# Nine changes of placement in an eight-sequence attention and routed-expert kernel

### Which function is being tuned?

```python
x = L0_attn_x                                   # (8, 512, 128)
x = x + attn(layernorm(x))
x = x + ffn(layernorm(x))

def attn(x):                                    # 16 heads of 8 (q, k) and 32 (v)
    Q, K, V = heads(x), heads(x @ Wk + bk), heads(x @ Wv + bv)
    o = softmax(Q K^T + causal) V
    return x + gelu(o, approximate=False) @ Wf + bf

def ffn(x):                                     # 8 heads of 64, 8 experts
    q, k = heads(x @ w_q), heads(x @ w_k)
    gates = sigmoid(x @ w_gate)                 # per token, head and expert
    sel = argmax(gates, axis=-1)
    gm = one_hot(sel) * gates
    values = einsum('bhne,ehdk,bnd->bhnk', gm, value_experts, x)
    out = softmax(q k^T / 8, causal) values
    out = einsum('bhne,ehkd,bhnk->bhnd', gm, output_experts, out)
    return out.sum(heads)
```

### What does the change do?

- Banks: the next x transposed goes to bank 7, its keys to bank 6, the four V tiles to banks 2, 3, 6 and 0. Banks 6 and 7 are those of attention's outputs (`ps_o`), and waits are added for it. q, k and expert values of layer F take banks 0 to 3 in turn in one common order (`FRONT`), in which the later q and k stand further apart among the values.
- The first two score units of layer A, and their exponentials, stand among the last maxima of group 2.
- The last ten operands of output experts instead of the last eight are left for the end of attention A and the turn, eight of them in `kept`, which lies on the memory of `s1k`; 8 instead of 10 products stand in attention A.
- The load of the next x, its statistics (VectorE, now step 44 of attention A) and its normalisation (GpSimd, now before the deviation of layer F) come earlier, with buffers of their own for both norms; the transposition comes at expert value 28; `xh` and `xl` are made apart from q's parts.
- The negation of group 1 of layer F stands at the start of its attention, the rows of group 3 one step later in the DMA order; the transposed maxima of group 0 come at value 27 instead of 25.
- For the last sequence 16 instead of 8 products stand in attention F.

```diff
-BANK = {("F", "xT", 0): 0, ("F", "gate", 0): 4, ("F", "gmT", 0): 4, ("A", "xT", 0): 0, ("A", "K", 0): 0,
+BANK = {("F", "xT", 0): 0, ("F", "gate", 0): 4, ("F", "gmT", 0): 4, ("A", "xT", 0): 7, ("A", "K", 0): 6,
         ("F", "acc", 0): 1, ("F", "out", 0): 5, ("A", "W", 0): 4}
-BANK.update({("F", "qk", u): u % 4 for u in range(8)})
-BANK.update({("F", "moe1", u): u % 4 for u in range(T * E)})
 BANK.update({(k, "T", g): 0 for k in "AF" for g in range(GROUPS)})
-BANK.update({("A", "V", t): 2 + t % 2 for t in range(T)})
+BANK.update({("A", "V", t): (2, 3, 6, 0)[t] for t in range(T)})
...
-VALUES_AT = {p: range(*r) for p, r in enumerate(((0, 0), (0, 12), (12, 22), (22, T * E)))}
-
-
-
-NEGATE_AT, TRANSPOSE_AT, COPY_AT = 23, 25, 25
+FRONT = [("qk", u) for u in range(4)] + [("moe1", n) for n in range(12)]
+for u, values in ((4, (12, 14)), (5, (14, 22)), (6, (22, 24)), (7, (24, T * E))):
+    FRONT += [("qk", u)] + [("moe1", n) for n in range(*values)]
+BANK.update({("F", *step): n % 4 for n, step in enumerate(FRONT)})
+
+
+
+NEGATE_AT, TRANSPOSE_AT, COPY_AT = 23, 27, 27
...
-TURN = E
+TURN = E + 2
...
+SCORES_AT = 10
...
-OUTPUTS = place([("F", UNITS["F"], 14, OUTPUTS_F), ("pre", STAGES * HG["A"], 0, OUTPUTS_PRE), ("A", 3 * STAGES * HG["A"], 0, 10)])
+OUTPUTS = place([("F", UNITS["F"], 14, OUTPUTS_F), ("pre", STAGES * HG["A"], 0, OUTPUTS_PRE), ("A", 3 * STAGES * HG["A"], 0, 8)])
...
-NEXT_AT = 7
+NEXT_AT, NEXT_X_AT = 44, 28
 HOTS_AT = {4: (0, 1), 17: (2,), 23: (3,)}
+
+
+OUTPUTS_LAST = {("F", u): [] for u in range(UNITS["F"])}
+for m in range(2 * E):
+    OUTPUTS_LAST["F", (14 + m // 2) if m < E else (18 + 3 * (m - E) // 4)].append(m)
+
+
+def placed(f):
+
+    return OUTPUTS if f + 1 < B else OUTPUTS_LAST
...
-        s1q, s1k = sb("s1q", [P, 8, S], F32R), sb("s1k", [P, 8, S], F32R)
+        s1q = sb("s1q", [P, 8, S], F32R)
+        with nc.sbuf_tensor("s1k", [P, 8, S], F32R) as s1k:
+            pass
+        kept = sb("kept", [P, 8, S])
...
-            kept = {24: xn["F"], 28: x_sb, 29: xn["A"]}
-            if u in kept:
-                return kept[u][:].rearrange("p t d -> p (t d)")
-            return masked[:, u - 25] if 25 <= u < 28 else at[:, u % 2]
+            return kept[:, u - 24] if u >= 24 else at[:, u % 2]
...
-        ps_m = [bank("ps_m0"), bank("ps_m1")] + ps_exp + ps_max
+        ps_m = [bank("ps_m0"), bank("ps_m1")] + ps_exp + ps_max + ps_o
...
+                if at_used.count(f - 1, T * E):
+                    sp.wait_ge(at_used.sem, at_used.count(f - 1, T * E))
...
-                if a + 1 < B and a == 0:
-                    sp.wait_ge(resid.sem, resid.count(a, 2))
-                    sp.dma_start(x_sb[:], x[a + 1].rearrange("(t p) d -> p t d", p=P)).then_inc(x_in.sem, 16)
                 for g in range(GROUPS):
                     maxima_rows("A", a, g)
+                    if g == 1 and a + 1 < B:
+                        sp.wait_ge(resid.sem, resid.count(a, 2))
+                        sp.dma_start(x_sb[:], x[a + 1].rearrange("(t p) d -> p t d", p=P)).then_inc(x_in.sem, 16)
...
-                    if g < 2:
-                        maxima_rows("F", f, 2 + g)
                     if g == 0:
+                        maxima_rows("F", f, 2)
                         sp.wait_ge(parts_out["k"].sem, parts_out["k"].count(f + 1, 16 * PARTS))
                     restack_k(g)
+                    if g == 1:
+                        maxima_rows("F", f, 3)
...
+                    pe.wait_ge(sums_out["F"].sem, sums_out["F"].count(a - 1, 3))
...
-                for u in range(8):
+                for kind, u in FRONT:
+                    if kind == "moe1":
+                        expert_value(f, u)
+                        if u == 11:
+                            gates_transposed(f)
+                        continue
                     wh, wl = ((wq_h, wq_l), (wkf_h, wkf_l))[u % 2]
                     c = slice(u // 2 * P, u // 2 * P + P)
                     dst = free("F", "qk", u, (qk_lo, f, u + 1))
                     mm3(dst[:], wh[:, c], wl[:, c], xh[:], xl[:]).then_inc(qk_ready.sem, 1)
                     if u == 0 and f > 0:
                         outputs_end(f - 1)
-                    if u % 2 == 1:
-                        expert_values(f, u // 2)
-                    if u == 3:
-                        gates_transposed(f)
-
-            def expert_values(f, pair):
-                for n in VALUES_AT[pair]:
+
+            def expert_value(f, n):
+                if True:
                     t, e = VALUES[n]
                     r = slice(t * P, t * P + P)
                     dst = free("F", "moe1", n, (based, f, t + 1) if e == 0 else (chosen, f, choices(n + 1)))
                     mm3(dst[:], xh[:, r], xl[:, r], ve_h[:, e], ve_l[:, e]).then_inc(moe1_ready.sem, 1)
                     if n == TRANSPOSE_AT:
                         maxima_transposed("F", f, 0)
+                    if n == NEXT_X_AT and f + 1 < B:
+                        transposed("A", f + 1)
...
+                        if b + 1 < B:
+                            pe.wait_ge(kf.sem, kf.count(b + 1, 1))
                     else:
                         pe.wait_ge(gelu_done.sem, gelu_done.count(b, 1 + T))
+                        if b + 1 < B:
+                            pe.wait_ge(q_r.sem, q_r.count(b + 1, 1))
+                            pe.wait_ge(xl_done["A"].sem, xl_done["A"].count(b + 1, 1))
...
+                        if g == 2 and n == SCORES_AT:
+                            rows_arrived(a, 0)
+                            score_unit("A", a, 0, 0, 0)
+                            score_unit("A", a, 0, 0, 1)
...
-                if f + 1 < B:
-                    transposed("A", f + 1)
...
-            for u in range(E - 1, T * E):
+            for u in range(2 * E - 1, T * E):
...
+                        if g == 2 and n == SCORES_AT:
+                            weights(k, b, 0, 0)
+                            weights(k, b, 0, 1)
...
-                    logs(k, b, 1)
                     for sent in pair_sent:
                         act.wait_ge(sent.sem, sent.count(b, 2 * 16 * SENDS))
                     act.wait_ge(rows_copied.sem, rows_copied.count(b, 4 * COPIES))
                     if b + 1 < B:
                         q_part0(b + 1)
+                    logs(k, b, 1)
+                    if b + 1 < B:
+                        act.wait_ge(moe1_ready.sem, moe1_ready.count(b, T * E))
+                        x_high("A", b + 1)
...
+                if b + 1 < B:
+                    inverse_deviation("A", b + 1)
+                    normalise_next(b)
                 inverse_deviation("F", b)
                 for p in range(4):
                     copy_rows(b, p)
-                    if p == 1 and b + 1 < B:
-                        inverse_deviation("A", b + 1)
-                        normalise_next(b)
...
-                elif u < 24 or u >= 30:
-                    dve.wait_ge(at_used.sem, at_used.count(f, (u if u < 24 else u - 6) - 1))
-                elif u == 24 and f + 1 < B:
-                    dve.wait_ge(den_done["A"].sem, den_done["A"].count(f + 1, UNITS["A"]))
-                    dve.wait_ge(resid.sem, resid.count(f + 1, 2))
+                elif u < 24:
+                    dve.wait_ge(at_used.sem, at_used.count(f, u - 1))
                 elif u == 24:
-                    dve.wait_ge(den_done["F"].sem, den_done["F"].count(f, UNITS["F"]))
+                    dve.wait_ge(s_ready["F"].sem, s_ready["F"].count(f, UNITS["F"]))
...
+                            if a + 1 < B and u == NEXT_AT:
+                                dve.wait_ge(x_in.sem, x_in.count(a + 1, 16))
+                                statistics("A", a + 1, x_sb)
...
+                    x_low("A", f + 1)
                     q_rest(f + 1)
+                negate("F", f, 1)
...
-                            if m == 1 and g + 1 < GROUPS:
+                            if m == 1 and 1 <= g and g + 1 < GROUPS:
...
-            for u in range(E, T * E):
+            for u in range(2 * E, T * E):
...
```

More of the change, by code:

```diff
@@ L203, in build @@
         mt_f = sb("mt_f", [16, 2, P])
-        st = sb("st", [P, T, 6])
-        mv = sb("mv", [P, T, 2])
-        veps, rstd = sb("veps", [P, T]), sb("rstd", [P, T])
+        st = {k: sb(f"st{k}", [P, T, 6]) for k in "AF"}
+        mv = {k: sb(f"mv{k}", [P, T, 2]) for k in "AF"}
+        veps, rstd = ({k: sb(f"{n}{k}", [P, T]) for k in "AF"} for n in ("veps", "rstd"))
         gmax, wmax = sb("gmax", [P, T * 8]), sb("wmax", [P, T * 8])
@@ L400, in layer_a @@
                     sp.dma_start(oe_sb[:], oe.rearrange("p (c d) -> p c d", d=D)).then_inc(oe_in.sem, 16)
[L402 to L407, removed]
             def store(f):
@@ L446, in _ @@
                 one_rows(b)
-                next_x(b)
                 if b > 0:
@@ L457, in _ @@
             mm = nc.tensor.matmul
-            banks = [None] * 6
+            banks = [None] * 8
             def mm3(dst, lh, ll, rh, rl):
@@ L651, in outputs @@
```

(81 more changed lines are left out.)

### What did one profiled run look like?

How to read it: one execution, slowest core, us unless ns; L and a number is a source line. 1 busy time by engine, 2 the same in 40 slices (tenths; PEclk the granted TensorE clock), 3 DMA queues, 4 the chain that set the end, 5 groups by cost and what they waited for, 6 DMA issues and landing times.

```text
span 1292.6 us, 19886 instructions
## 1 busy us (share of the span) xinstructions
PE 1124.5 (87%) x5720; PEld 625.1 (48%) x5720; DVE 866.5 (67%) x2691; ACT 966.5 (75%) x2663; POOL 360.2 (28%) x460
## 2 busy tenths in 40 slices
PE   2687898998889998899989989899888998889998
PEld 1125643466434654357443564346643475435753
DVE  4735866577664967758676586658776486775845
ACT  3885788857886778966888578886788677896660
POOL 1023313232132512333232331323213251233210
PEclk7588999999999999999999999999998999999999
DMA  6211141022300323003320214102330032300220
GB/s 191 67 67 37 48 116 37 4 66 81 91 13 7 80 86 81 2 15 71 98 70 2 52 47 117 37 4 66 83 93 10 4 83 86 82 3 8 70 50 25
DMA packets 43645, 72.72 MB, mean 56 GB/s; under 512 B 9664, under 2 KB 25408, under 8 KB 43216
## 3 DMA queue, kind: packets, MB, share of 16 engines
q1 hardware_dynamic: 38416, 54.67, 15.5%
q10 hardware_dynamic: 5120, 16.78, 5.1%
HBM read 45.34 MB, written 8.80 MB: 42 GB/s over the span
## 4 chain that ended last, share of the span: by engine, by line
PE 48%; ACT 26%; DVE 11%; issue 6%; DMA 3%; POOL 2%; SPq 1%; ACTq 1%; DVEq 0%; POOLq 0%
ACT masked L860 15%; PE ps_m L649 9%; PE ps_o L637 8%; ACT pt L929 8%; PE ps_exp L550 3%; PE ps_exp L462 3%; PE ps_max L550 3%; DVE masked L1217 3%; PE ps_exp L464 2%; PE ps_exp L463 2%; PE ps_max L746 2%; DVE pt L1379 2%; PE ps_m L462 2%; PE ps_exp L552 2%; PE ps_m L464 2%
## 5 line engine op out<-in xcount | busy, mean ns | idle before, releaser
L1217 DVE CUSTOM_DVE_ANT_0 masked<-ps_max,mask 128x512 f32<-128x512 f32 (+3 forms) x768 | 352.7, 486 | 194.1 <-PE ps_max L550 108.7
L860 ACT ACTIVATE masked<-masked,low 128x512 f32<-128x512 f32 (+3 forms) x768 | 422.8, 553 | 51.9 <-DVE low L1217 49.0
L929 ACT ACTIVATE pt<-ps_exp 128x384 f32<-128x384 f32 (+1 forms) x480 | 240.7, 520 | 73.8 <-PE ps_exp L550 32.8
L1090 POOL TENSOR_SCALAR_AFFINE_SELECT pt<-pt 128x512 f32<-128x512 f32 (+2 forms) x192 | 139.0, 724 | 535.5 <-ACT pt L929 535.5
L649 PE MATMUL ps_m<-at,oe_sb 128*128 128x512 f32 x416 | 214.9, 605 | 0.1
L637 PE MATMUL ps_o<-pt,val 128*32 128x128 f32 (+6 forms) x1536 | 180.3, 450 | 10.8 <-POOL pt L1090 10.7
L550 PE MATMUL ps_max<-s2k,s1q 72*128 72x512 bf16 (+3 forms) x512 | 131.5, 319 | 36.2 <-DVE low L1217 19.7
L860 ACT ACTIVATION_READ_ACCUMULATOR masked<-masked,low 128x1 f32 x768 | 146.3, 191 | 0.0
L1268 DVE TENSOR_TENSOR at<-osb,hots 128x512 f32<-128x512 f32 x166 | 119.0, 721 | 17.9 <-PE ps_m L649 17.9
L550 PE MATMUL ps_exp<-s1q,s2k 75*128 75x384 bf16 (+3 forms) x384 | 98.6, 311 | 32.2 <-ACT pt L929 30.5
L550 PEld LDWEIGHTS ps_max<-s2k,s1q 72*128 72x128 bf16 x512 | 45.9, 99 | 137.4 <-DVE low L1217 78.7
(11 more groups left out here) (172 smaller groups left out, 1931.4 us busy)
## 6 DMA issues: line engine op xcount, KB each, us to landing
hots<-hot_d ACTq DMA_DIRECT2D x64, 256.0 KB, 4.8
s1q<-parts_q SPq DMA_DIRECT2D x96, 96.0 KB
s2k<-parts_k SPq DMA_DIRECT2D x96, 96.0 KB
s1q<-pt SPq DMA_DIRECT2D x64, 128.0 KB, 2.3
s1k<-pt SPq DMA_DIRECT2D x64, 128.0 KB, 2.3
parts_q<-pt SPq DMA_DIRECT2D x24, 128.0 KB, 2.3
parts_k<-pt SPq DMA_DIRECT2D x24, 128.0 KB, 3.0
x_sb<-in_x SPq DMA_DIRECT2D x8, 256.0 KB, 2.8
```

What stands on the lines that cost most here:

```text
L860: last = nc.scalar.activation(e, e, ACT.Exp, bias=low[:, g % 2, c:c + 1], scale=-1.0, accum_out=den[:, g % 2, c:c + 1])
L929: nc.scalar.activation(pt[:, (n % 2) * 4 + j, 0:c1 - c0], score_bank(k, u)[:, c0:c1], ACT.Exp).then_inc(exp_done[k].sem, 1)
L1090: nc.gpsimd.affine_select(out=v, in_=v, compare_op=ALU.is_ge, fill=0.0, base=0, pattern=[[0, HG[k]], [0, m], [1, P]], channel_multiplier=- ...
L1217: last = v.tensor_tensor_reduce(out=masked[:, u % JUNK, c0:c0 + w], in0=src[:, c0:c0 + w], in1=mask[:, S - w:S], scale=-1.0, scalar=POS, o ...
```

### How fast was the old version?

| | |
|---|---|
| time, median of 3 runs | 1306.97 us (1305.66 to 1310.4) |
| profiled execution, its own time | 1294.37 us |
| span of the profiled execution | 1292.6 us |
| mean granted TensorE clock | 0.971 |
| PE, busy | 1124.5 us (87%) |
| ACT, busy | 966.5 us (75%) |
| DVE, busy | 866.5 us (67%) |
| POOL, busy | 360.2 us (28%) |
| chain that ended last, by engine | PE 48%, ACT 26%, DVE 11%, issue 6%, DMA 3%, POOL 2% |

### Did it help?

The edit hardly moved the run time (-0.48%).

The changed kernel took 1299.82 us (median of 20 runs, 1289.74 to 1307.19) against 1305.23 us before (20 runs): a ratio of 0.9952, 95% interval 0.9933 to 0.9971. It is faster by 0.5%, 5.4 us; the forecast was 18 us, and 1289 us. The time lies inside the stated range (1272 to 1303 us), the gain is less than a third of the one forecast. The profiled execution took 1297.79 us, with a span of 1295.8 us.

What follows compares the result with a forecast made beforehand. TensorE, busy 87% of the span, was taken as the bound: 4.0 us of waits times 7 sequences, 28 us, less two fifths leaves 17, plus about 1.5 at the end: 18 us off 1307, 1289 us, 8 times in 10 between 1272 and 1303.

Steps and rivals of the forecast that it cites:

- The change takes away no matmul, so only the stops can be won: Whole kernel: TensorE, busy 87% of the span, keeps all its matmuls, so only its brief waits for ScalarE or VectorE shrink.
- The two score units made ahead win 1.5 of the 3.6 us behind exponentials: Middle sequence of 154 us: two score units made ahead take 1.5 us off TensorE's 3.6 us of waits behind exponentials.
- The stretch at 520 to 530 us, busy for 7.27 of 10 us, is room to fill: Middle sequence, 520 to 530 us: TensorE is busy only 7.27 of 10 us; the two early score units fill part.
- The other waits: Middle sequence: V's copy (1.1 us) and xl (0.8 us) waits fall; earlier negation wins 0.6 of 1.6 us behind negated maxima.
- Two fifths come back as other waits: Seven sequences: with ScalarE at 75% and its work kept, two fifths of 28 us won return as waits; 17 us remain.
- The tail: End of kernel: 8 products fewer shorten it by 7.4 us but mostly lengthen the last attention; gain about 1.5 us.
- GpSimd ahead of the deviation of layer F, the stated way to slower: Next layer norm delays layer F's deviation, up to 4.2 us in each of 7 sequences: 1318 us; chance of slower 0.05.

### Why was the prediction wrong?

**The main cause of the small gain.** The rearranged kernel is 5.4 us faster instead of 18 because two score units and their exponentials, moved among the last maxima of layer A, leave TensorE with a stop of 1.65 us after which its granted clock falls to 1.2 GHz for 6.8 to 13.7 us, in each of the seven later sequences. Six small matmuls put into that place, whose results nobody reads, took the kernel from 1299.8 to 1278.0 us (0.9773 of the kernel before, 0.9713 to 0.9832). With the two score units alone put back it took 1284.9 us; with them alone added to the kernel before, that one went to 1314.0 us (1.0061, 1.0020 to 1.0103). The low clock costs the changed kernel 15 to 23 us, and the rest of the change is worth 22 to 30 us against the 1306.9 us of the kernel before beside these runs. In the seven stretches of each trace from the first exponentials of a layer A to its end, three kernels with the early units and without extra matmuls have a fall in 21 of 21, and the kernel before (two traces) and the one with the units put back in 5 of 21.

**"The change takes away no matmul, so only the stops can be won": the step that failed.** It is true of the number of matmuls, and it took their duration as fixed. PE's busy time rose from 1124.5 to 1146.7 us with 5720 matmul instructions in both traces; 7.7 us of that stand before 110 us and are in part the favourable start of the first trace (below). In layer A, eight matmuls of the product with V took 1.94 us where they had taken 1.06. The forecast left the granted clock out, as if it were a constant of the kernel; in these runs it changes with the order of the same work.

**"The two score units made ahead win 1.5 of the 3.6 us behind exponentials": wrong in sign.** In a middle sequence PE's wait for exponentials fell from 3.6 us in four stops to 2.9 us in three, the longest 1.65 us. ScalarE probably sets the pace there: in the stop of the kernel before it was busy for 1.97 of 2 us and TensorE for 0.47, and its work was moved, not cut.

```profile
521.00:523.00 2.00, 0.47 (x3) 0.17 (x2) 1.90 (x5) 1.97 (x7) 1.40 (x1) 1.00 0.00 0
```

Where the clock stayed up, the stretch from the first exponentials of a layer A to its end took 52.33 us both with the early units and six extra matmuls and without either: no win of theirs is seen there. With the falls they cost about 3 us in each sequence.

**"The stretch at 520 to 530 us, busy for 7.27 of 10 us, is room to fill": read only halfway.** TensorE was busy for 73% of it. Such a stretch can be filled, but work taken out of its neighbourhood had a price here. In the kernel before it stops twice, for 1.53 and 1.07 us, and kept its clock in six of seven sequences of one trace and in five of seven of another. In the changed kernel the score matmuls stand ahead of the stop. It isn't the length of one stop that decides: with the early units and ten products in attention A there are three stops of 0.6, 0.8 and 1.1 us instead of the one of 1.65, and the clock falls in seven of seven all the same. The Trainium skill, "TensorE: Matmul & The Clock Gate", section "HAM oscillation — how this bites in real kernels", tells of a kernel whose wait for DMA ahead of every tile brings the clock down, so that each tile starts cold. The trace agrees in that the fall comes back in every round, here once in each later sequence. It differs in the rest: the stops here are for ScalarE, 1.65 us at most and shorter than the waits of that kernel, and the fall stands some 16 us behind the start of layer A.

**The other waits: right in kind, but more came back than forecast.** V's copy (1.1 us), xl (0.8 us) and 0.9 of the 1.6 us behind the negated maxima went away: 2.8 us, where 2.5 were forecast for the three. "Two fifths come back as other waits" was of the right kind: matmuls into bank 0 now wait 1.5 and 1.0 us for copies of transposed maxima that lie in the same bank, and the first F maxima 0.9 us for VectorE. Those three are 3.4 us in a sequence, where two fifths of 4.0 are 1.6: the term was too small. Not forecast was what ten operands left for the end of attention A and the turn gave: the wait for the normalised x of layer F, 12.5 us in eight sequences, is 3.8 us in the first alone, since products now cover it. With ten products put back into attention A and eight left, that wait is 12.0 us again; the time, 1300.4 us, shows no clear change. With the six extra matmuls in both kernels the change is worth 24 to 27 us (1301.8 and 1278.0 us), against the 18 forecast in all: with the clock held the forecast would have been too low.

**The tail: right in kind, near in size by luck.** It was to lose eight products, which lengthen the last attention instead, for a gain of 1.5 us. The last chain of products shrank from 23.21 us to this, in the chain of waits of the changed kernel:

```profile
1275.48 15.58 PE ps_m L667 x34
```

Eight products are gone from it. From the start of the last turn to the end the two first traces take 117.6 and 116.4 us: 1.1 us won, 1.5 forecast. But the changed kernel has a fall of 3.4 us in it, from 1251 us on. With the six extra matmuls that fall is absent too, and it takes 114.7 us: 2.9 us won.

**GpSimd ahead of the deviation of layer F, the stated way to slower: it did not happen.** The wait that it would have lengthened is the one that fell to 3.8 us; and with ten products put back, so that nothing more than before covers it, it was 12.0 us in all, against 12.5 before the change.

**The trace of before was taken as typical.** It was 1294.4 us beside a median of 1307.0. A second trace of the same kernel spans 1306.2 us: the first turn comes 3.3 us later, and the clock falls in two attentions A, which take 58.7 us instead of 53.6. That did not move the ratio, but it hid that the place was already on the edge. It also overstates the rise of PE's busy time, as the low clock at the start was shorter in it. PE from 0 to 110 us, before and after (60.83 and 68.56 us busy, at a mean granted clock of 0.75 and 0.63), and on the page of the second trace of before:

```profile
0.00:110.00 110.00, 60.83 (x315) 22.75 (x315) 53.19 (x203) 74.50 (x207) 15.41 (x22) 0.75 0.31 96
```
```profile
0.00:110.00 110.00, 68.56 (x297) 24.50 (x297) 52.22 (x197) 74.59 (x206) 18.40 (x26) 0.63 0.30 96
```
```profile
PE 1140.4 (87%) x5720; PEld 630.8 (48%) x5720; DVE 866.3 (66%) x2691; ACT 967.3 (74%) x2663; POOL 359.0 (27%) x460
```

The first turn of the changed kernel begins at 106.9 us, against 100.0 and 103.2 in the two traces before. How much of this is the change's is not settled.

### What carries over to other kernels?

When work is moved out of a stretch in which TensorE already waits, look at the granted clock in short windows before and after, and at how long the same matmuls take there: if they take longer, the win of the waits is being paid back in clock. One trace is not enough for it: two of the same kernel differ by 16 us in PE's busy time here (1124.5 and 1140.4). The cheapest test is a handful of matmuls into an idle bank at the stop; if the kernel becomes faster with more work, the clock was the loss, and real work (here the two score units) can stand at that place. Time the parts of a combined change one by one: without the early score units the change gave 22 us or more, and they took back some 15 to 20.

### What did the runs show of the hardware that was not expected?

- The same stop does not always bring the fall, and a longer stop is not the worse one. With stops of 1.53 and 1.07 us the kernel before had it in one of seven sequences in one trace and in two of seven in another. With one of 1.65 us the changed kernel had it in seven of seven; with the early units alone in the kernel before, the stops were 0.6, 0.8 and 1.1 us, and it came in seven of seven too. What decides, and why a fall lasts 3.4 us in one sequence and 13.7 us in another, is not settled by these runs.
- The granted clock of a trace can miss a low stretch. In the second trace of the kernel before, the row from 60 to 80 us says 1.00, but eight matmuls of the product with V take 1.87 us in it, as they do at 1.2 GHz, and its mean clock of 0.982 is higher than the 0.971 of the faster trace. The Trainium skill, "TensorE: Matmul & The Clock Gate", section "Seeing it yourself", warns that clock events in a trace have been seen to be unreliable; this trace agrees. Durations of one kind of matmul are the surer sign.
- A matmul stream that is longer can be faster: 48 matmuls more, 1.24 us for five of them, and 21.8 us less in all.
